# Selective scan: the product of delta u and B made on TensorE by diagonal matrices, and read by the scan from PSUM

## The edit

TensorE makes the product of delta u and B. `pe_delta` gets 32 more matmuls that compute B with time on the partitions, into bank 6, and ScalarE copies it to `BT`. At the start of a pass `pe_turn` turns `du` by 32 transposes into the eight banks, and ScalarE copies it to `duT` (time on the partitions, channels along the free dimension; `act_turned`). In each step ScalarE writes four diagonal matrices of 128 by 128 into `Dg`, each the identity scaled by a column of `BT`. For each chunk TensorE multiplies four blocks of `duT`, as weights, by the four diagonal matrices, which gives delta u times B for 128 channels and 512 time steps in one of three banks (4 to 6, in turn). The scan reads it there. `dve_dB` and the spread of B go; the spread of C has one bank (7). `pe_sum` is called for two chunks at a time and stands three pairs of chunks behind the products. `du` of half 1 is made at the start of a pass and no more at step 3; `dve_y` of half 0 stands inside step 17; `pe_gate` of half 0 stands behind the last products and waits for the last scans. `dbl` has 16 rows in use and needs no zeroing.

```diff
     def pe_delta(self, e, sq):
...
+        if sq > 0:
+            e.wait_ge(K.av, ("6 z", sq - 1, 1, 2))
+        if sq > 2:
+            e.wait_ge(K.vv, ("6 turned", sq - 1, 2))
+        for tb in range(8):
+            for c in range(4):
+                t = e.matmul(PS[:, 6, 16 * tb:16 * tb + 16], self.u[:, c, 128 * tb:128 * tb + 128], self.xpw[:, c, 32:48], start=c == 0, stop=c == 3)
+        t.then_inc(K.mm, ("6 BT", sq))
...
-    def pe_spread(self, e, sq, k):
...
+    def pe_turn(self, e, sq):
+
+        K = self.K
+        for tb in range(8):
+            e.wait_ge(K.vv, ("6 du", sq, tb // 4))
+            for c in range(4):
+                t = e.transpose(K.PS[:, (tb + 4) % 8, 128 * c:128 * c + 128], self.du[:, c, 128 * tb:128 * tb + 128], K.ident)
+            t.then_inc(K.mm, ("6 duT", sq, tb))
+
+    def pe_C(self, e, sq, k):
+        K = self.K
         half, n = divmod(k, 16)
...
+        if k == 0:
+            e.wait_ge(K.av, ("6 duT", sq, 3))
+        else:
+            e.wait_ge(K.av, ("6 C", sq, k - 1))
+        e.matmul(K.PS[:, 7, :], bc(self.eye3[0:96, 16 + n:17 + n], [96, 128]), self.bcs[0:96, self.half(half)], start=True,
                  stop=True).then_inc(K.mm, ("6 C", sq, k))
 
+    def pe_dB(self, e, sq, k, g):
+        K = self.K
+        half, n = divmod(k, 16)
+        e.wait_ge(K.av, ("6 diag", sq, k))
+        e.wait_ge(K.av, ("6 duT", sq, 4 * half + 3))
+        for c in (2 * g, 2 * g + 1):
+            x = 4 * k + c
+            if x >= 3:
+                e.wait_ge(K.vv, ("6 h", sq, *divmod(x - 3, 4)))
+            for j in range(4):
+                t = e.matmul(K.PS[:, 4 + x % 3, 128 * j:128 * j + 128], self.duT[:, 4 * half + j, 128 * c:128 * c + 128],
+                             self.Dg[k % 2][:, 128 * j:128 * j + 128], start=True, stop=True)
+            t.then_inc(K.mm, ("6 dB", sq, k, c))
...
     def pe_gate(self, e, sq, half):
...
-            elif c < 2:
-                e.wait_ge(K.vv, ("6 dB", sq, 30 + c))
+            elif c < 3:
+
+                e.wait_ge(K.vv, ("6 h", sq, *divmod((126, 127, 125)[c], 4)))
             else:
-                e.wait_ge(K.av, ("6 C", sq, 28 + c))
+                e.wait_ge(K.av, ("6 C", sq, 31))
...
+            self.pe_turn(e, sq)
+            self.pe_C(e, sq, 0)
+            for p in range(64):
+                k, g = divmod(p, 2)
+                self.pe_dB(e, sq, k, g)
+                if p >= 3:
+                    self.pe_sum(e, sq, *divmod(p - 3, 2))
+                if g == 1 and k + 1 < 32:
+                    self.pe_C(e, sq, k + 1)
+            self.pe_gate(e, sq, 0)
+            for p in range(61, 64):
+                self.pe_sum(e, sq, *divmod(p, 2))
             self.pe_gate(e, sq, 1)
...
+    def act_turned(self, e, sq, half):
+        K = self.K
+        for tb in range(4 * half, 4 * half + 4):
+            e.wait_ge(K.mm, ("6 duT", sq, tb))
+            e.activation(self.duT[:, tb, :], K.PS[:, (tb + 4) % 8, :], ACT.Copy).then_inc(K.av, ("6 duT", sq, tb))
+
     def act_spread(self, e, sq, k):
...
+        if k >= 3:
+            e.wait_ge(K.gv, ("6 hC", sq, k - 3, 1))
+        if k >= 2:
+            e.wait_ge(K.mm, ("6 dB", sq, k - 2, 3))
+        for j in range(4):
+            t = e.activation(self.Dg[x][:, 128 * j:128 * j + 128], K.ident, ACT.Copy, scale=self.BT[:, 4 * half + j, n:n + 1])
+        t.then_inc(K.av, ("6 diag", sq, k))
...
+            self.act_turned(e, sq, 0)
             self.act_spread(e, sq, 0)
+            self.act_turned(e, sq, 1)
             self.act_spread(e, sq, 1)
...
-    def dve_dB(self, e, sq, k):
...
-        e.wait_ge(K.vv, ("6 dB", sq, k))
...
+            e.wait_ge(K.mm, ("6 dB", sq, k, c))
+            e.tensor_tensor_scan(out=h[:, c, :], data0=self.dA[x][:, c, :], data1=K.PS[:, 4 + (4 * k + c) % 3, :],
                                  initial=0.0 if half == 0 else self.hl[:, n, c:c + 1], op0=ALU.mult, op1=ALU.add).then_inc(K.vv, ("6 h", sq, k, c))
+            if k == 17 and c == 1:
+                self.dve_y(e, sq, 0)
```

More of the change, by code:

```diff
@@ L2086, in __init__ @@
         self.u, self.de, self.du = take([4, S]), take([4, S]), take([4, S])
-        self.dbl_at = K.scr.at
-        self.dbl = take([S])
         self.MO = take([NT, D])
@@ L2091, in __init__ @@
         self.dA = [take([4, 512]) for _ in range(2)]
-        self.dB = [take([4, 512]) for _ in range(2)]
+        self.dbl = self.dA[1].rearrange("p a b -> p (a b)")[:, 0:S]
+        t_at = K.scr.at
+        self.duT = take([8, 512])
+        self.zs = [self.duT[:, 4 * z:4 * z + 4, :] for z in range(2)]
+        dg_at = K.scr.at
+        self.Dg = [take([512]) for _ in range(2)]
+        self.BT = take([8, 16])
         self.Cs = [take([512]) for _ in range(3)]
@@ L2149, in pe_delta @@
                 e.wait_ge(K.av, ("6 dbl", sq, half))
-                e.matmul(PS[:, bank, :], self.dtw[:, 128 * c:128 * c + 128], self.dbl[:, self.half(half)], start=True,
+                e.matmul(PS[:, bank, :], self.dtw[0:16, 128 * c:128 * c + 128], self.dbl[0:16, self.half(half)], start=True,
                          stop=True).then_inc(K.mm, ("6 dt", sq, half, c))
-    def pe_spread(self, e, sq, k):
-        K, PS = self.K, self.K.PS
-        half, n = divmod(k, 16)
[L2156 to L2163, removed]
-                 stop=True).then_inc(K.mm, ("6 C", sq, k))
@@ L2167, in pe_sum @@
+    def pe_sum(self, e, sq, k, g):
         K = self.K
         n = k % 16
-        for c in range(4):
+        e.wait_ge(K.gv, ("6 hC", sq, k, g))
+        for c in (2 * g, 2 * g + 1):
             if k == 16:
                 e.wait_ge(K.vv, ("6 y", sq, 0, c))
-            e.wait_ge(K.gv, ("6 hC", sq, k, c // 2))
+            elif k == 0:
+                e.wait_ge(K.av, ("6 duT", sq, 4 + c))
             t = e.matmul(K.PS[:, c, :], K.ident, self.h[k % 2][:, c, :], start=n == 0, stop=n == 15)
-            if c % 2 == 1:
-                t.then_inc(K.mm, ("6 y", sq, k, c // 2))
+        t.then_inc(K.mm, ("6 y", sq, k, g))
@@ L2282, in act_delta @@
             e.activation(self.dbl[0:16, self.half(half)], PS[0:16, 4 + half, :], ACT.Copy).then_inc(K.av, ("6 dbl", sq, half))
+        e.wait_ge(K.mm, ("6 BT", sq))
+        e.activation(self.BT.rearrange("p t n -> p (t n)"), PS[:, 6, 0:128], ACT.Copy).then_inc(K.av, ("6 BT", sq))
         for half in range(2):
@@ L2316, in act_gate @@
             e.wait_ge(K.mm, ("6 z", sq, half, c))
-            e.activation(self.dB[half][:, c, :], K.PS[:, 4 + c, :], ACT.Silu).then_inc(K.av, ("6 z", sq, half, c))
+            e.activation(self.zs[half][:, c, :], K.PS[:, 4 + c, :], ACT.Silu).then_inc(K.av, ("6 z", sq, half, c))
     def act_out(self, e, sq, tiles):
@@ L2458, in dve_gated @@
                 e.wait_ge(K.av, ("6 z", sq, half, c))
-                e.tensor_tensor(d, d, self.dB[half][:, c, :], ALU.mult).then_inc(K.vv, ("6 gated", sq, half, c))
+                e.tensor_tensor(d, d, self.zs[half][:, c, :], ALU.mult).then_inc(K.vv, ("6 gated", sq, half, c))
     def dve_out(self, e, sq, tiles, own):
@@ L2507, in dve @@
             e.meet(K.marks, ("6 pass", sq))
-            self.dve_dB(e, sq, 0)
+            self.dve_du(e, sq, 1)
             for k in range(32):
-                if k == 16:
-                    self.dve_y(e, sq, 0)
-                    self.dve_dB(e, sq, 16)
-                if k == 3:
-                    self.dve_du(e, sq, 1)
                 self.dve_h(e, sq, k)
-                if k + 1 < 32 and k != 15:
-                    self.dve_dB(e, sq, k + 1)
             self.dve_y(e, sq, 1)
```

26 lines of the change are left out of this document (4 added, 22 removed).

## The computation

```python
xx = concatenate([x, flip(x, axis=1)], axis=0)     # 2 sequences and their reverses
xz = xx @ in_proj_w;  xc, z = split(xz, 2)          # 512 channels each
xc = silu(causal_conv4(xc))                         # u
dbl = xc @ x_proj_w
dt, Bm, Cm = dbl[..., :16], dbl[..., 16:32], dbl[..., 32:48]
delta = softplus(dt @ dt_proj_w + dt_proj_b)
A = -exp(A_log)                                     # 512 x 16
def step(h, t):                                     # over 1024 time steps
    h = h * exp(d_t[..., None] * A) + (d_t * u_t)[..., None] * B_t[:, None, :]
    return h, einsum('bdn,bn->bd', h, C_t)
y = (ys + xc * D) * silu(z)
m = y @ out_proj_w
mo = m[:2] + flip(m[2:], axis=1)
```

## Baseline

| | |
|---|---|
| Median of 3 runs | 6869.22 us (6868.11 to 6871.92) |
| The profiled execution, its own time | 6882.91 us |
| Its span, first to last instruction | 6881.1 us |
| Busy over the span: PE, DVE, ACT, POOL | 5489.6, 4369.7, 2682.5, 1843.5 us |
| Mean granted TensorE clock | 0.884 of full speed |
| Scans, L91, all shapes | 544 instructions, 886.0 us busy |
| DVE products with a PSUM operand, all shapes of the group | 176 instructions, 304.9 us busy |

### Its profile

One profiled execution on the slowest core, in us unless ns is written; L12 is line 12 of the kernel. 1 busy time (PEld: TensorE's weight loads), 2 busy tenths in 40 slices (PEclk: granted clock), 3 DMA queues, 4 the chain that ended last, 5 costly groups with the idle time before them and its releaser, 6 DMA issues. The chain is left out here.

```text
span 6881.1 us, 71419 instructions
## 1 busy us (share of the span) xinstructions
PE 5489.6 (80%) x27810; PEld 2820.4 (41%) x27826; DVE 4369.7 (64%) x6727; ACT 2682.5 (39%) x3991; POOL 1843.5 (27%) x1876
## 2 busy tenths in 40 slices
PE   7978999998678666565665878996868878799876
PEld 4434445445444323232232454333754445433344
DVE  5656776774753797989989325774236754578512
ACT  4543444440152333334333213664114555366500
POOL 2302333330140253534535102211132313221022
PEclk9989999997889778888878968998988989799888
DMA  1000000000000000000000000001430000000032
GB/s 47 1 3 1 1 1 1 1 1 19 26 1 7 25 0 0 0 0 0 0 0 0 0 9 38 1 1 44 161 132 1 1 15 1 28 1 1 27 104 81
DMA packets 47888, 134.74 MB, mean 20 GB/s; under 512 B 4822, under 2 KB 31990, under 8 KB 41534
## 3 DMA queue, kind: packets, MB, share of 16 engines
q1 hardware_dynamic: 38094, 77.67, 3.3%
q0 software_dynamic: 9456, 52.50, 2.1%
HBM read 99.42 MB, written 31.20 MB: 19 GB/s over the span
## 5 line engine op out<-in xcount | busy, mean ns | idle before, releaser
L73 PE MATMUL PS<-SC 128*32 128x512 f32 (+11 forms) x12656 | 2568.8, 458 | 630.3 <-DVE SC L82 504.3
L79 ACT ACTIVATE SC<-PS 128x1024 f32<-128x1024 f32 (+7 forms) x2545 | 1924.2, 781 | 1875.3 <-PE PS L73 1537.4
L94 DVE TENSOR_REDUCE SC<-PS 128x1 f32<-128x512 f32 (+5 forms) x2368 | 1516.1, 680 | 614.8 <-PE PS L73 602.3
L82 POOL TENSOR_TENSOR SC<-SC 128x1024 f32<-128x1024 f32 (+3 forms) x892 | 1282.9, 1445 | 1807.0 <-ACT SC L79 1387.5
L73 PEld LDWEIGHTS PS<-SC 128*32 128x32 f32 (+5 forms) x12656 | 940.1, 120 | 1934.0 <-DVE SC L82 619.8
L73 PE MATMUL PS<-AR 128*128 128x512 f32 (+8 forms) x4286 | 1237.6, 405 | 88.0 <-DVE SC L82 35.9
L73 PE MATMUL PS<-SC,AR 128*128 128x512 f32 (+7 forms) x1952 | 892.9, 601 | 62.0 <-DVE SC L82 20.6
L76 PE MATMUL PS<-AR,SC 128*104 128x128 bf16 (+3 forms) x4564 | 526.7, 261 | 476.9 <-DVE SC L85 217.8
L91 DVE TENSOR_TENSOR_SCAN SC<-SC 128x512 f32<-128x512 f32 (+1 forms) x544 | 886.0, 1690 | 15.0 <-ACT SC L79 3.5
L73 PEld LDWEIGHTS PS<-AR 128*128 128x128 f32 (+4 forms) x4286 | 666.1, 180 | 536.6 <-issue 327.1
L79 ACT ACTIVATE SC<-SC 128x512 f32<-128x512 f32 (+7 forms) x870 | 439.9, 562 | 998.3 <-DVE SC L91 742.0
(11 more groups left out here) (70 smaller groups left out, 1703.9 us busy)
## 6 DMA issues: line engine op xcount, KB each, us to landing
xg<-AR SPq DMA_DIRECT2D x20, 512.0 KB, 5.3
SC<-in_pk11e SPq DMA_DIRECT2D x8, 1152.0 KB, 6.6
SC<-in_pk11e SPq DMA_DIRECT2D x8, 1028.0 KB, 5.1
SC<-xg SPq DMA_DIRECT2D x23, 256.0 KB, 3.0
yg<-SC SPq DMA_DIRECT2D x23, 256.0 KB, 2.2
SC<-xg SPq DMA_DIRECT2D x8, 512.0 KB, 6.1
yg<-SC SPq DMA_DIRECT2D x8, 512.0 KB, 3.3
AR<-in_pk SPq DMA_DIRECT2D x2, 1562.0 KB, 8.5
```

The costliest lines, as they stand in the source:

```text
L73: return Step(self.real and self.real.matmul(*a, **k))
L79: return Step(self.real and self.real.activation(*a, **k))
L82: return Step(self.real and self.real.tensor_tensor(*a, **k))
L94: return Step(self.real and self.real.tensor_reduce(*a, **k))
```

## Timing with the edit

Faster: a run takes 2.8% less time than it did.

| | before | after |
|---|---|---|
| Median of 4 runs each, on the same chip | 6869.93 us (6868.11 to 6871.92) | 6678.34 us (6674.70 to 6680.89) |
| Ratio, with its 95% interval | 1 | 0.9718 (0.9705 to 0.9731) |
| Mean granted TensorE clock | 0.884 | 0.914 |

What follows compares the result with a forecast made beforehand. VectorE bounds the kernel before, TensorE the changed one. A pass loses 57.4 us and gains 9.1 ahead of it, net 48.3, 193 in four: median from 6869.2 to 6676 us, range 6640 to 6780.

Steps and rivals of the forecast that it cites:

- The step: Steady scan stage: TensorE becomes the bound, with products 3.62, sums 3.43 and spread 0.22, together 7.27 us a step.
- That rival (6766): In each step, switching TensorE between products, sums and spread costs 0.1 us in seven groups: 6766 us, chance 0.11.
- that one (6915): Rival: waits hold TensorE in every step and its mean clock stays near 0.80: 6915 us, chance 0.07.
- The scan from PSUM: VectorE's scan with one operand in PSUM takes 1.2 us, between bounds of 1.18 and 3.3.
- The rival of the held scan (6907): GpSimd's two instructions a step each still hold one scan by 2.1 us: 6907 us, chance 0.06.
- The start of a pass: From the first transpose to the first sum: 21.2 us, of which 4.3 us are lost to TensorE.
- the 32 transposes stand ahead of the first product: 64 records: Start of a pass on TensorE: the transposes take 9.4 us, like a 64-record stream from a cold start.
- Ahead of a pass: From the end of dbl to the last Abs: 21.4 us instead of 12.3, so 9.1 us more a pass.
- the 12.0 taken: Ahead of a pass: time for the matmuls for B, 64 records, with 7.2 us as the other end.
- the rival in which they keep it (6651): The matmuls for B stay at full clock: 6.2 us less a pass, 6651 us, chance 0.08.
- 8 records in about 5.1 us, then 8 more at 0.429, 8.5 together: Ahead of a pass: the dtw products begin at half clock, then run at full-clock spacing, 8.5 us together.
- the zeroing that goes: Zeroing of dbl, done once and hidden in the kernel before; its removal was given no time in the sum.

Runs made afterwards that it cites:

- e5_one: Changed kernel, but VectorE makes one of the four products of a step (chunk 3) in its PSUM bank from a spread row of B: 6597.2 us.
- e1_scan_sbuf: Changed kernel, but the scan takes its second operand from the SBUF tile du instead of the PSUM bank: 6885.6 us.
- e3_rows: Changed kernel, but the dtw products use all 128 rows again, with dbl zeroed once a pass by VectorE: 6653.66 us.
- e2_before_psum: Kernel before, product kept on VectorE but unused; the scan reads the spread row of B in PSUM, spread and gate wait later: 6586.5 us.
- e6_two: Changed kernel, but VectorE makes two of the four products of a step (chunks 1 and 3) in their PSUM banks: 6530.40 us.
- e4_bt_late: Changed kernel, but the 32 matmuls for B stand behind the projection out instead of ahead of the dtw products, which keep 16 rows: 6644.28 us.

## Looking back

### Why the prediction was right

*The step* (7.27 forecast, 7.23 measured) came from the right rows. The products take 0.112 us each as the stream of another stage had it, the sums 0.429, and what the unbroken streams could not show, the switch from one to the other, costs nothing: the records add up to the step (32 x 0.112 + 8 x 0.429 + 0.22 = 7.23). That rival (6766) falls. The clock is at 1.00 all through, so that one (6915) falls too, and e5_one shows that it is the sum of the records that bounds, and not a loop over the banks.

*The scan from PSUM* (1.2 us forecast, 1.24 measured) was taken from the product beside it in the earlier trace rows. The rival of the held scan (6907) falls, and e1_scan_sbuf shows what it would have been: 6885.6. Its price was 21 us too high. One reading against it was weak: the prediction set the product at 2503.93 (2.26 us, GpSimd beside it) against the one at 2513.07 (2.25), but GpSimd ran beside that one too. The first product of pass 0, ahead of GpSimd's first instruction in it (2344.66), gives the comparison:

```profile
2513.22 2.37 POOL L82 TENSOR_TENSOR SC<-SC 128x1024 f32<-128x1024 f32 x1 [1.16 <-DVE SC L91]
2337.93 2.29 DVE L82 TENSOR_TENSOR SC<-SC,PS 128x2048 f32<-128x2048 f32 x1 [0.87 <-PE PS L73]
```

2.29 us alone and 2.26 beside GpSimd: the conclusion stands.

*The start of a pass* was 2.7 us too long (21.2 forecast, 18.5 measured). The term at fault is "the 32 transposes stand ahead of the first product: 64 records": a transpose is one record, not two as a float32 matmul is, 32 in 6.37 us. The earlier trace rows had 32 records too, and I read them without asking how many transposes they were. ScalarE ends its copies of half 0 at 4.3 us instead of 6.3, which is 2.0 of the 2.7. With the 0.04 us of each step it makes the pass 3.9 us shorter than forecast (249.3 against 253.2).

*Ahead of a pass* it was 3.9 us too short (9.1 forecast, 13.0 measured). The matmuls for B took 8.9 to 11.5 us, within the bounds and all below the 12.0 taken. The clock fell inside them, so the rival in which they keep it (6651) falls. The failed step is the next one, "8 records in about 5.1 us, then 8 more at 0.429, 8.5 together": it took the earlier trace rows, where the matmuls had 128 rows, for matmuls of 16, though the changed kernel has `[0:16]` there. They took 14.02. I had cost the zeroing that goes at nothing because it was hidden; what it bought was the clock. e3_rows measures the term with 128 rows: 8.49 in pass 0, 8.93 to 9.69 in the others.

*The projection out* behind it ran late, too, which was not in the sum: the stretch from Exp to the meeting grew by 0.9 us in pass 2 and by 3.1 us in pass 3.

So the 2.3 us between forecast and median are luck in part: two errors of 3.9 us a pass had opposite signs, and the rest was small. The step, which carries most of the gain, was right by its mechanism.

*What the sum did not ask* was whether both parts of the change were needed. It gave VectorE a loss of 2.26 + 2.1 us a step, which is right, and then found TensorE at 7.27. e1_scan_sbuf takes back the second part only and loses the whole gain; e2_before_psum takes only the second part and has a step of 7.06.

### What to carry to other kernels

Before moving work off the engine that bounds, look for an instruction of it that is longer than its twins and see who ends just ahead of it: here a scan of 3.3 us among three of 1.27, which an operand in PSUM cured. When a product can be made on either of two engines, share it until their sums per step meet (5.87 and 5.88 us in e6_two), rather than moving all of it. A cut that saves no time where it is made, such as 16 rows in place of 128, has to be asked for what it does to the clock.

### What the runs showed of the hardware

- Float32 matmuls on 16 of the 128 rows did not bring the clock back: 16 of them in one piece stayed at 1.2 GHz for 14.02 us, in all four passes, and with zeros in the other rows the clock rose to 2.4 GHz during the fourth in pass 0 (8.49 us, e3_rows). Nor did they keep it: in e4_bt_late they began at 2.4 GHz behind `dbl`, 0.43 us each, and the clock fell to 1.2 GHz while they ran, in passes 0 and 3.
- Transposes do bring it back. Here the clock of the 32 transposes of pass 0, after 15.93 us of idle time:

```profile
2338.00:2342.00 4.00, 4.00 (x19) 4.00 (x20) 2.19 (x1) 2.17 (x4) 0.00 (x0) 0.50 0.00 0
2342.00:2344.00 2.00, 2.00 (x14) 2.00 (x13) 0.00 (x0) 1.98 (x6) 0.00 (x0) 0.64 0.00 0
```

  It begins to rise in the second stretch. The Trainium skill, "TensorE: Matmul & The Clock Gate", Part 4: PE-mode transpose, says that they do not count; this trace differs, as the earlier trace rows did.
- A VectorE product of 128 x 512 that reads and writes the same PSUM bank takes 0.68 to 0.70 us in e5_one and e6_two, the scan behind it starts 0.58 to 0.61 us after its start, and GpSimd beside it takes its usual 2.35 us.
